# Early stage of a two-layer adaLN kernel: finer turns of seven streams, and squarings of one side with a transpose

## The chip, the cores and the metric

One Trainium2 chip, all eight cores. Each core computes its share of the output (one batch element and half of its tokens) from its own copy of the weights; the cores exchange nothing. The time is in device microseconds, that of the slowest core.

## The reference

The reference is two transformer blocks with adaptive layer norm, float32 throughout. Each block derives six vectors from a condition: shift, scale and gate for its two halves. What is computed in the stage that the change touches is the first half of block 0, the products that need no token, and the matrix exponentials of block 1:

```
h = layernorm(x) * (1 + ca) + sa                   # modulation from silu(c) @ wmod0
p = h @ proj_w + proj_b                            # three groups of 128 columns
v = p[0]
for stage in 0, 1:                                 # long convolution by rfft
    v = irfft(rfft(v) * rfft(filter[stage])) * p[stage + 1]
x = x + ga * v
h = layernorm(x) * (1 + cb) + sb                   # input of the expert lookup and its dense part
...
for i in 0, 1, 2:                                  # in block 1's mixture of experts
    moe_out = moe_out @ expm(gens[i])              # gens antisymmetric, 128 x 128
```

Behind this stage come the product-key expert lookup of block 0, differential attention with 16 heads and a mixture of eight experts.

## The kernel before

The kernel is written with one instruction stream per engine and semaphores between them. Each engine has a program of named parts (functions under `@part`), and one order (`whole_order`) calls the parts by name; every engine runs those of its own in that order, so the order of the calls is the order in each engine's queue. In the names of the profile TensorE is PE, VectorE DVE, ScalarE ACT and GpSimd POOL.

The early stage is told by four streams, each a generator that yields between turns: c, the convolution (`convolution_order`); s, the set-up (`setup_order`: modulation of both blocks, the filters' spectra, constants, key products); r, the rotations (`rotations_order`: the three matrix exponentials); w, the splits of weights into a high and a low part (`weights_order`). The string `EARLY_TURNS` is written by hand, one letter a turn:

```
EARLY_TURNS = """
    csrrccrcsrccsrswcrcswrcsrcsrscrsccrcrcrcrcrcrcrcccc"""
```

The convolution: statistics of x on VectorE (`norm_statistics`), a power on GpSimd (`norm_power`), the rows (`norm_rows`, L1892), a transpose on TensorE (`norm_turn`, L936), scale and shift on ScalarE into hT0 (`norm_scale`, L1360), four projections (`project`, L945) with a sum of the bias each on VectorE (`keep_projection`, L1900), then twice: two folds on VectorE (`fold_halves`, L1908 and L1909), a spectrum of 16 matmul records on TensorE (`spectrum`, L953), its copy on ScalarE, four operations that multiply by the filter on VectorE (`filtered`, L1915 to L1919), an inversion of 16 records (`invert`, L963), and two sums and a product (`convolved`, L1925 to L1928). Then the residual (L1934, L1936), and the second norm, whose output hT feeds the main stage. A float32 matmul shows as two records, a transpose as one.

The exponentials: a Taylor series of the scaled generators (`products_of` 1 to 4 on TensorE, `square`, `cube`, `middle_terms`, `whole_series` on VectorE, `lower_terms` on GpSimd), kept as X and its transpose side by side (side 0 and 1) less the identity, then eleven squarings (`square_again`, L891, and `keep_square`, L1869), each for three matrices: both sides by a matmul, and 2X + XX by one VectorE operation over 256 columns. `add_identity` (L1874) closes them; five whole squarings (`square_whole`, L898) follow inside the main stage, `ff_main`, whose first matmul is L1019.

On GpSimd lie the constants (`select_constants`: eight rank_ident and sel_x), the low part of Wv (`low_values`, wv_lo, four sums over 512 columns) and that of the first query and key pairs (`low_early_pairs`, four sums over 384 columns). SP issues all transfers in one queue in the order of its program.

## Time and profile before

| | us |
|---|---|
| profiled execution, its own time | 278.96 |
| its span, first to last instruction, slowest core | 277.7 |
| spans of the eight cores | 273.6 to 277.7 |
| timed runs | 277.19, 288.15, 290.19 |
| median of the timed runs | 288.15 |
| TensorE busy in the span | 239.4 |
| VectorE busy | 179.9 |
| ScalarE busy | 144.4 |
| GpSimd busy | 116.7 |

The span is what the profile's views cover; the execution's own time holds 1.26 more around it. Busy times of matmuls are modelled, since matmuls are pipelined. All rows below are of the slowest core of the profiled execution.

### The profile page before, as it was taken

Reading aid. Unit: us, or ns where it says so; the run is one execution under the profiler, and the core shown is the slowest. Engines: PE = TensorE matmul, PEld = TensorE weight load, DVE = VectorE, ACT = ScalarE, POOL = GpSimd, SP = SyncE. Lnnn points to the kernel's source line nnn. Section 1 sums busy time; section 2 is a strip of 40 time slices with the busy share of each in tenths; the row PEclk is TensorE's granted clock in tenths of the full one; section 3 lists DMA queues with packets and bytes.
Section 4 is the critical chain, followed back from the end, with each engine's and each line's share of the span. In section 5 each row is a group of like instructions: output and inputs, shape, how many; then the busy total and the mean of one; then the engine's idle time right before and its main releaser. Section 6 shows DMA issues by size and latency. Waiting matters only on the chain.

```text
span 277.7 us, 5083 instructions; the slowest of 8 cores (273.6 to 277.7 us)
## 1 busy us (share of the span) xinstructions
PE 239.4 (86%) x1698; PEld 169.5 (61%) x1698; DVE 179.9 (65%) x645; ACT 144.4 (52%) x337; POOL 116.7 (42%) x183
## 2 busy tenths in 40 slices
PE   0499589695989999689798989999999999988992
PEld 0489489685655655356575545556555555766991
DVE  3267458679698999968652665646556565327566
ACT  2101532200674596496757687688767566406810
POOL 1049926001032333663711355586688543503601
PEclk9999779979999999999989999999999999999799
DMA  7999993000000000000000000000000310000000
GB/s 143 180 317 252 309 300 111 2 0 0 2 1 0 4 1 1 0 2 0 0 0 2 0 0 5 0 2 2 0 1 4 93 62 2 0 2 2 0 2 19
DMA packets 7658, 12.67 MB, mean 46 GB/s; under 512 B 592, under 2 KB 5584, under 8 KB 7248
## 3 DMA queue, kind: packets, MB, share of 16 engines
q1 hardware_dynamic: 7632, 12.35, 16.4%
q8 instruction: 14, 0.23, 0.4%
q14 instruction: 12, 0.10, 0.1%
HBM read 12.21 MB, written 0.13 MB: 44 GB/s over the span
## 4 chain that ended last, share of the span: by engine, by line
PE 62%; DVE 18%; issue 5%; ACT 5%; POOL 4%; DMA 4%; SPq 1%; DVEq 0%; POOLq 0%; ACTq 0%
PE bank L1209 8%; PE bank L1177 8%; PE ranks L1193 7%; PE bank L1140 5%; DMA xm_b<-in_gens 4%; PE bank L1157 3%; PE bank L1131 3%; PE ranks L891 2%; PE bank L1019 2%; PE bank L953 2%; PE bank L963 2%; PE bank L853 2%; PE ranks L883 2%; DVE prob L1996 2%; PE bank L1224 2%
## 5 line engine op out<-in xcount | busy, mean ns | idle before, releaser
L1716 POOL TENSOR_SCALAR prb<-prb,rnorm,map_scale 128x512 f32<-128x512 f32 (+3 forms) x64 | 38.2, 609 | 31.8 <-DVE rnorm L2116 31.5
L1521 ACT ACTIVATE prb<-prb,negmax 128x512 f32<-128x512 f32 (+3 forms) x64 | 35.2, 553 | 9.6 <-DVE negmax L2107 9.6
L2107 DVE CUSTOM_DVE_ANT_0 prb<-bank,mask 128x512 f32<-128x512 f32 (+3 forms) x64 | 28.7, 486 | 15.6 <-PE bank L1177 15.4
L1177 PE MATMUL bank<-kT,qT 64*64 64x512 f32 (+3 forms) x256 | 24.6, 454 | 0.3 <-issue 0.3
L1193 PE MATMUL ranks<-ident,prb 128*128 128x128 f32 x160 | 24.0, 281 | 0.8 <-ACT prbT L1535 0.7
L2129 DVE COPY prbT<-ranks 128x512 f32<-128x512 f32 (+1 forms) x16 | 10.0, 625 | 21.6 <-PE ranks L1193 21.6
L1193 PEld LDWEIGHTS ranks<-ident,prb 128*128 128x128 f32 x160 | 17.4, 140 | 6.6 <-issue 3.7
L1019 PE MATMUL bank<-mpair,hT 128*128 128x512 f32 x32 | 16.6, 621 | 2.4 <-ACT prob L1402 1.6
L1869 DVE SCALAR_TENSOR_TENSOR xm_e<-xm_e,ranks 128x256 f32<-128x256 f32 x22 | 8.8, 418 | 12.0 <-PE ranks L891 11.9
L891 PE MATMUL ranks<-xm_e 128*128 128x128 f32 x88 | 12.8, 291 | 3.1 <-DVE xm_e L1869 3.1
L1209 PE MATMUL bank<-prbT,vv 128*64 128x192 f32 (+2 forms) x192 | 15.4, 285 | 0.0
L1209 PEld LDWEIGHTS bank<-prbT,vv 128*64 128x64 f32 x192 | 9.8, 136 | 7.7 <-issue 7.2
L891 PEld LDWEIGHTS ranks<-xm_e 128*128 128x128 f32 x88 | 11.7, 205 | 4.0 <-DVE xm_e L1869 3.5
L1639 POOL TENSOR_TENSOR rstd<-rstd,minus_half 128x4 f32<-128x4 f32 x2 | 2.1, 1026 | 24.5 <-DVE rstd L1886 24.5
L1402 ACT ACTIVATE prob<-bank,negbest 128x512 f32<-128x512 f32 x16 | 10.7, 682 | 2.9 <-PE bank L1019 2.9
L1521 ACT ACTIVATION_READ_ACCUMULATOR prb<-prb,negmax 128x1 f32 x64 | 12.1, 189 | 0.0
L1996 DVE SCALAR_TENSOR_TENSOR prob<-ranks,prob 128x1024 f32<-128x1024 f32 x8 | 9.7, 1213 | 2.2 <-PE ranks L1013 2.2
L1360 ACT ACTIVATE hT<-bank,modT 128x512 f32<-128x512 f32 x2 | 1.6, 778 | 17.6 <-PE bank L936 9.6
L1177 PEld LDWEIGHTS bank<-kT,qT 64*64 64x64 f32 x256 | 6.7, 131 | 6.2 <-issue 6.2
L1535 ACT ACTIVATE prbT<-ranks 128x512 f32<-128x512 f32 (+1 forms) x16 | 8.6, 537 | 3.5 <-PE ranks L1193 3.4
L1419 ACT ACTIVATE prob<-prob,rsum 128x512 f32<-128x512 f32 x16 | 10.3, 708 | 0.0
L2003 DVE TENSOR_TENSOR prob<-prob,bank 128x1024 f32<-128x1024 f32 x8 | 9.8, 1221 | 0.1
(332 smaller groups left out, 638.1 us busy)
## 6 DMA issues: line engine op xcount, KB each, us to landing
wv<-in_Wv SPq DMA_DIRECT2D x1, 1024.0 KB, 13.3
wq<-in_Wq SPq DMA_DIRECT2D x1, 1024.0 KB, 18.1
wk<-in_Wk SPq DMA_DIRECT2D x1, 1024.0 KB, 21.2
ew<-in_ew SPq DMA_DIRECT2D x1, 1024.0 KB, 9.4
ew2T<-in_ew2T SPq DMA_DIRECT2D x1, 1024.0 KB, 7.1
wmod<-in_wmod SPq DMA_DIRECT2D x2, 384.0 KB, 13.2
c_filt_sb<-in_c_filt SPq DMA_DIRECT2D x1, 768.0 KB, 10.8
c_fwd_sb<-in_c_fwd SPq DMA_DIRECT2D x1, 512.0 KB, 10.6
```

The costliest lines, as they stand in the source:

```text
L891: last = T.matmul(product(i)[:, side, :], xe[:, i, 1 - side, :], xe[:, i, side, :], start=True, stop=True)
L1019: T.matmul(LOGIT[h % 2][:, :], tokens(n), mpair[:, h, :, :].rearrange("p i j -> p (i j)"), start=True, stop=True).then_inc(ff_logit, 1)
L1140: last = T.matmul(bank[at][:, :], w[:, m, g, :], h[:, :], start=(k == 0), stop=(k == 2))
L1177: last = T.matmul(scores_at(n, i)[BLOCK * m:BLOCK * m + BLOCK, :], qT[g % 2][head, m, b, :], kT[g % 2][head, m, 0:(b + 1) * P], start=True ...
L1193: last = T.transpose(turned_at(b, i)[:, kc * P:(kc + 1) * P], prb[b][:, i, kc * P:(kc + 1) * P], ident[:, :])
L1209: last = T.matmul(MIXED[DH * i:DH * i + DH, kc * BLOCK:BLOCKS * BLOCK], vv[kc][:, 2 * g + i, m, :], turned_tile(g, kc, i, m), start=(kc == ...
L1402: A.activation(prob[n % 3][:, h, :], LOGIT[h % 2][:, :], ACT.Exp, bias=negbest[n % 2][:, h:h + 1]).then_inc(ff_prob, 1)
L1419: last = A.activation(prob[n % 3][:, h, :], prob[n % 3][:, h, :], ACT.Silu, scale=rsum[n][:, h:h + 1])
L1521: A.activation(v, v, ACT.Exp, scale=-1.0, bias=negmax[b][:, i:i + 1], accum_out=rowsum[b][:, i:i + 1]).then_inc(at_exp, 1)
L1716: last = G.tensor_scalar(prb[b][:, i, :], prb[b][:, i, :], rnorm[b][:, i:i + 1], map_scale[:, 0:1], ALU.mult, ALU.mult)
L1996: V.scalar_tensor_tensor(p, ranks[:, :].rearrange("p (h e) -> p h e", h=2), 2.0 * TOP, p, ALU.is_ge, ALU.mult).then_inc(ff_mask, 1)
L2107: V.tensor_tensor_reduce(prb[b][:, i, :], scores_at(n, i), mask[:, at_mask:at_mask + width], -DH ** -0.5, LARGEST, ALU.add, ALU.min, negma ...
```

## The change

The early stage's order is written in finer turns: most parts that shared a turn get one of their own, and `pair_keys`, the constants and the lambdas become streams p, k and l, so that seven streams are interleaved by a new string. The convolution goes first: after the first norm only two of the six modulation columns of block 0 are made (`modulate(0)`, `keep_modulation(0)`, into bank 3), the other four in a part `modulate_rest` behind the projections. The four projections write four banks (4 to 7) and don't wait for each other. The key products move ahead of the modulation's rows, and `gate_factor`, a new GpSimd part, multiplies the last projection group by the gate, so that `residual` is one sum; `convolved(1)` waits for it.

The transfers: c_fwd is issued ahead of the generators (xb); behind c_inv SP waits until c_fwd has landed; then w_q, keysT, the long row and wmod1 come ahead of Wv, Wq and Wk.

Each early squaring computes side 0 only: one matmul and one VectorE operation over 128 columns per matrix, then a transpose of the new side 0 on TensorE and a copy by ScalarE into side 1 (`keep_square` on ScalarE, new semaphores sq_half and sq_turned). On TensorE the three transposes follow the three matmuls directly.

```diff
@@ -385,18 +385,19 @@
             SP.dma_start(wmod[0], a["wmod0"]).then_inc(mod0_in, 16)
             SP.dma_start(proj_w, a["proj_w"]).then_inc(proj_in, 16)
             SP.dma_start(row[:, 0:BIASES], a["rows"][0:1, 0:BIASES].broadcast_to([P, BIASES])).then_inc(bias_in, 16)
+            SP.dma_start(c_fwd, a["c_fwd"].rearrange("p (c r) -> p c r", c=TAPS // P)).then_inc(fwd_in, 16)
             SP.dma_start(xb, a["gens2"].rearrange("p (i t d) -> p i t d", i=NROT, t=2)).then_inc(rot_in, 16)
-            SP.dma_start(c_fwd, a["c_fwd"].rearrange("p (c r) -> p c r", c=TAPS // P)).then_inc(fwd_in, 16)
             SP.dma_start(taps, a["filter"].rearrange("p (o c d) -> p o c d", o=ORDER, c=TAPS // P)).then_inc(filt_in, 16)
             SP.dma_start(c_filt, a["c_filt"].rearrange("p (m c r) -> p m c r", m=3, c=TAPS // P)).then_inc(filt_in, 16)
             SP.dma_start(c_inv, a["c_inv"].rearrange("p (c t) -> p c t", c=S // P)).then_inc(inv_in, 16)
+            SP.wait_ge(fwd_in, 16)
+            SP.dma_start(w_q, a["W_q"].rearrange("p (c d) -> p c d", c=4)).then_inc(keys_in, 16)
+            SP.dma_start(keysT, a["keysT"].rearrange("p (c k) -> p c k", c=4)).then_inc(keys_in, 16)
+            SP.dma_start(row[:, BIASES:ROW_LEN], a["rows"][0:1, BIASES:ROW_LEN].broadcast_to([P, ROW_LEN - BIASES])).then_inc(row_in, 16)
+            SP.dma_start(wmod[1], a["wmod1"]).then_inc(mod1_in, 16)
             SP.dma_start(wv[:, :, :, :], a["Wv"].rearrange("d (h m c) -> d h m c", h=H1, m=2)).then_inc(wv_in, 16)
-            SP.dma_start(row[:, BIASES:ROW_LEN], a["rows"][0:1, BIASES:ROW_LEN].broadcast_to([P, ROW_LEN - BIASES])).then_inc(row_in, 16)
             SP.dma_start(wq[:, :, :, :], a["Wq"].rearrange("d (m g c) -> d m g c", m=2, g=PAIRS)).then_inc(qk_in, 16)
             SP.dma_start(wk[:, :, :, :], a["Wk"].rearrange("d (m g c) -> d m g c", m=2, g=PAIRS)).then_inc(qk_in, 16)
-            SP.dma_start(wmod[1], a["wmod1"]).then_inc(mod1_in, 16)
-            SP.dma_start(w_q, a["W_q"].rearrange("p (c d) -> p c d", c=4)).then_inc(keys_in, 16)
-            SP.dma_start(keysT, a["keysT"].rearrange("p (c k) -> p c k", c=4)).then_inc(keys_in, 16)
             SP.dma_start(w_up[:, :], a["W_upT"]).then_inc(ff_in, 16)
             SP.dma_start(w_down[:, :, :], a["W_downT"].rearrange("(c p) d -> p c d", p=P)).then_inc(ff_in, 16)
             SP.dma_start(downT[:, :], a["downT"]).then_inc(ff_in, 16)
...
@@ -422,34 +423,53 @@
             do("modulate", 0)
             do("keep_modulation", 0)
             yield
+            do("modulate_rest")
+            yield
+            do("keep_rest")
+            yield
             for o in range(ORDER):
                 do("filter_spectrum", o)
                 do("keep_filter", o)
                 yield
-            do("clear_constants")
-            do("select_constants")
+            do("key_products")
+            do("keep_key_products")
             yield
             do("spread_modulation", 0)
             do("keep_rows", 0)
             yield
-            do("lambdas")
+            do("gate_factor")
             yield
             do("modulate", 1)
+            yield
             do("keep_modulation", 1)
-            do("whole_lambda")
             yield
             do("spread_modulation", 1)
             do("keep_rows", 1)
             yield
-            do("key_products")
-            do("keep_key_products")
+
+        def pairs_order(do):
+            do("pair_keys")
+            yield
+
+        def constants_order(do):
+            do("clear_constants")
+            yield
+            do("select_constants")
+            yield
+
+        def lambda_order(do):
+            do("lambdas")
+            yield
+            do("whole_lambda")
             yield
 
         def weights_order(do):
             do("high_values")
+            yield
             do("low_values")
             yield
             do("high_early_pairs")
+            yield
             do("low_early_pairs")
             yield
 
...
@@ -457,16 +477,21 @@
             do("scale_generators")
             yield
             do("products_of", 1)
+            yield
             do("square")
+            yield
             do("lower_terms")
             yield
             do("products_of", 2)
+            yield
             do("cube")
             yield
             do("products_of", 3)
+            yield
             do("middle_terms")
             yield
             do("products_of", 4)
+            yield
             do("whole_series")
             yield
             for k in range(SQUARINGS - WHOLE_SQUARINGS):
...
@@ -486,16 +511,16 @@
             yield
             for t in range(NT):
                 do("project", t)
+                yield
                 do("keep_projection", t)
                 yield
             for o in range(ORDER):
                 do("fold_halves", o)
+                yield
...
@@ -512,14 +538,17 @@
             do("norm_scale", 1)
             yield
             do("sim_ahead", 0)
+            yield
             do("up_ahead", 0)
             yield
             do("first_pairs")
             yield
             do("up_ahead", 1)
+            yield
             do("sim_ahead", 1)
             yield
             do("up_ahead", 2)
+            yield
             do("up_ahead", 3)
             yield
             do("first_best")
...
@@ -703,11 +732,13 @@
 
 
         EARLY_TURNS = """
-            csrrccrcsrccsrswcrcswrcsrcsrscrsccrcrcrcrcrcrcrcccc"""
+            cscccccccccsrrccssrrclrsckkrrsrrsccrwcwrsscrwcsprcscrcrrcrcr
+            clrwcccccrccrcr"""
 
         def whole_order(do):
             do("begin")
-            in_turn(EARLY_TURNS, c=convolution_order(do), s=setup_order(do), r=rotations_order(do), w=weights_order(do))
+            in_turn(EARLY_TURNS, c=convolution_order(do), s=setup_order(do), r=rotations_order(do), w=weights_order(do),
+                    p=pairs_order(do), k=constants_order(do), l=lambda_order(do))
             do("ff_main")
             heads = [mixture_head(do, s) for s in range(SLOTS)]
             for _ in attention_order(do):
...
@@ -835,9 +866,15 @@
                 if l == 0:
                     T.wait_ge(small_done, 1)
                 else:
-                    T.wait_ge(filt_kept, ORDER)
-                for s in range(6):
-                    last = T.matmul(MS[0][:, s:s + 1], wmod[l][:, s * D:(s + 1) * D], silT[:, l:l + 1], start=True, stop=True)
+                    T.wait_ge(msim_kept, 1)
+                for s in range(6) if l else range(2):
+                    last = T.matmul(MS[1 - l][:, s:s + 1], wmod[l][:, s * D:(s + 1) * D], silT[:, l:l + 1], start=True, stop=True)
+                last.then_inc(mod_ps, 1)
+
+            @part
+            def modulate_rest():
+                for s in range(2, 6):
+                    last = T.matmul(MS[0][:, s:s + 1], wmod[0][:, s * D:(s + 1) * D], silT[:, 0:1], start=True, stop=True)
                 last.then_inc(mod_ps, 1)
 
             @part
...
@@ -865,7 +902,7 @@
             @part
             def key_products():
                 T.wait_ge(keys_in, KEYS_IN)
-                T.wait_ge(rows_kept, 2)
+                T.wait_ge(filt_kept, ORDER)
                 for ph in range(2):
                     for h in range(PH):
...
@@ -878,6 +915,8 @@
             def products_of(n):
                 left, right = ((xb, xb), (xb2, xb), (xb3, xp), (xb3, xe))[n - 1]
                 T.wait_ge(xm_ready, n)
+                if n == 1:
+                    T.wait_ge(cv_pv, NT)
                 for i in range(NROT):
                     for side in range(2):
                         last = T.matmul(product(i)[:, side, :], left[:, i, 1 - side, :], right[:, i, side, :], start=True, stop=True)
@@ -887,9 +926,10 @@
             def square_again(k):
                 for i in range(NROT):
                     T.wait_ge(sq_kept, NROT * k + i + 1)
-                    for side in range(2):
-                        last = T.matmul(product(i)[:, side, :], xe[:, i, 1 - side, :], xe[:, i, side, :], start=True, stop=True)
-                    last.then_inc(sq_ps, 1)
+                    T.matmul(product(i)[:, 0, :], xe[:, i, 1, :], xe[:, i, 0, :], start=True, stop=True).then_inc(xm_ps, 1)
+                for i in range(NROT):
+                    T.wait_ge(sq_half, NROT * k + i + 1)
+                    T.transpose(product(i)[:, 1, :], xe[:, i, 0, :], ident[:, :]).then_inc(sq_turned, 1)
 
             def square_whole(k):
                 T.wait_ge(whole_kept, k + 1)
...
@@ -931,7 +971,7 @@
                 T.wait_ge(ln_hat, k + 1)
                 T.wait_ge(ident_in, 16)
                 if k:
-                    T.wait_ge(msim_kept, 1)
+                    T.wait_ge(rows_kept, 2)
                 for t in range(NT):
                     last = T.transpose((CONV[0], AHEAD[0])[k][:, t * P:(t + 1) * P], (xhat, hat)[k][:, t, :], ident[:, :])
                 last.then_inc(ln_ps, 1)
@@ -940,9 +980,7 @@
             def project(t):
                 T.wait_ge(ln_h, 1)
                 T.wait_ge(proj_in, 16)
-                if t >= 2:
-                    T.wait_ge(cv_pv, t - 1)
-                T.matmul(CONV[t % 2][:, 0:3 * D], hT0[:, t * P:(t + 1) * P], proj_w[:, :], start=True, stop=True).then_inc(cv_proj, 1)
+                T.matmul(bank[4 + t][:, 0:3 * D], hT0[:, t * P:(t + 1) * P], proj_w[:, :], start=True, stop=True).then_inc(cv_proj, 1)
 
             @part
             def spectrum(o):
...
@@ -1295,6 +1333,12 @@
                 A.activation(silT[:, :], cT, ACT.Silu).then_inc(small_done, 1)
 
             @part
+            def keep_square(k):
+                for i in range(NROT):
+                    A.wait_ge(sq_turned, NROT * k + i + 1)
+                    A.activation(xe[:, i, 1, :], product(i)[:, 1, :], ACT.Copy).then_inc(sq_kept, 1)
+
+            @part
             def keep_filter(o):
                 A.wait_ge(filt_ps, o + 1)
                 A.activation(filt[:, o, 0:2, :, :].rearrange("p f c d -> p (f c d)"), MS[1][:, :], ACT.Copy)
...
@@ -1634,6 +1678,12 @@
                 G.tensor_tensor(flat(xb), flat(xb), flat(xt), ALU.add).then_inc(xm_terms, 1)
 
             @part
+            def gate_factor():
+                G.wait_ge(cv_pv, NT)
+                G.wait_ge(rows_kept, 1)
+                G.tensor_tensor(pv[:, :, ORDER, :], pv[:, :, ORDER, :], rows(modB[0][:, 0, :]), ALU.mult).then_inc(cv_gated, 1)
+
+            @part
             def norm_power(k):
                 G.wait_ge(ln_var, k + 1)
                 G.tensor_tensor(rstd[:, :], rstd[:, :], minus_half[:, :], ALU.pow).then_inc(ln_rstd, 1)
...
@@ -1778,13 +1828,27 @@
 
             @part
             def keep_modulation(l):
-                V.wait_ge(mod_ps, l + 1)
-                dve.did(V.tensor_copy(modT[l][:, :], MS[0][:, 0:6]))
+                if l:
+                    V.wait_ge(mod_ps, 3)
+                    whole_modulation(1, slice(0, 6))
+                else:
+                    V.wait_ge(mod_ps, 1)
+                    V.tensor_scalar(modT[0][:, 1:2], MS[1][:, 1:2], 1.0, None, ALU.add)
+                    V.tensor_copy(modT[0][:, 0:1], MS[1][:, 0:1]).then_inc(mod_kept, 1)
+
+            @part
+            def keep_rest():
+                V.wait_ge(mod_ps, 2)
+                whole_modulation(0, slice(2, 6))
+
+            def whole_modulation(l, columns):
+                dve.did(V.tensor_copy(modT[l][:, columns], MS[0][:, columns]))
                 dve.settle()
                 g = modT[l][:, 2::3]
                 dve.did(V.tensor_scalar(gate_sign[:, :], g, 0.0, 2.0, ALU.is_ge, ALU.mult))
                 dve.did(V.tensor_scalar(gate_neg[:, :], g, -1.0, 0.25, ALU.mult, ALU.max))
-                dve.did(V.tensor_scalar(modT[l][:, 1::3], modT[l][:, 1::3], 1.0, None, ALU.add))
+                shifted = modT[l][:, 1::3] if l else modT[l][:, 4:5]
+                dve.did(V.tensor_scalar(shifted, shifted, 1.0, None, ALU.add))
                 dve.settle()
                 dve.did(V.tensor_tensor(g, g, gate_neg[:, :], ALU.max))
                 dve.settle()
...
@@ -1865,8 +1929,8 @@
             @part
             def keep_square(k):
                 for i in range(NROT):
-                    V.wait_ge(sq_ps, NROT * k + i + 1)
-                    V.scalar_tensor_tensor(xe[:, i, :, :], xe[:, i, :, :], 2.0, product(i), ALU.mult, ALU.add).then_inc(sq_kept, 1)
+                    V.wait_ge(xm_ps, 4 * NROT + NROT * k + i + 1)
+                    V.scalar_tensor_tensor(xe[:, i, 0, :], xe[:, i, 0, :], 2.0, product(i)[:, 0, :], ALU.mult, ALU.add).then_inc(sq_half, 1)
 
             @part
             def add_identity():
...
@@ -1925,15 +1989,14 @@
                 dve.did(V.tensor_tensor(spec[:, 0, :, :], spec_t[:, 0, :, :], odd, ALU.add))
                 dve.did(V.tensor_tensor(spec[:, 1, :, :], spec_t[:, 0, :, :], odd, ALU.subtract))
                 dve.settle()
+                if o + 1 == ORDER:
+                    V.wait_ge(cv_gated, 1)
                 dve.did(V.tensor_tensor(pv[:, :, o + 1, :], spec.rearrange("p h t d -> p (h t) d"), pv[:, :, o + 1, :], ALU.mult))
 
             @part
             def residual():
-                V.wait_ge(rows_kept, 1)
-                dve.settle()
-                dve.did(V.tensor_tensor(pv[:, :, 0, :], pv[:, :, ORDER, :], rows(modB[0][:, 0, :]), ALU.mult))
-                dve.settle()
-                V.tensor_tensor(x[:, :, :], x[:, :, :], pv[:, :, 0, :], ALU.add).then_inc(cv_done, 1)
+                dve.settle()
+                V.tensor_tensor(x[:, :, :], x[:, :, :], pv[:, :, ORDER, :], ALU.add).then_inc(cv_done, 1)
                 V.wait_ge(cv_done, 1)
 
 
```

## Rows read from the trace of the kernel before

**Rows 1.** Windows: stretch; length; PE, PEld, DVE, ACT, POOL busy; clock; DMA share, GB/s.

```profile
30.00:78.00 48.00, 37.75 (x253) 33.16 (x254) 34.92 (x111) 14.51 (x26) 11.98 (x12) 0.89 0.29 90
```

**Rows 2.** Chain of waits, three pieces: start, length, what.

```profile
3.51 9.79 DMA xm_b<-in_gens
...
77.89 1.96 PE bank L1019 x4
...
80.70 1.34 PE bank L898 x12
```

**Rows 3.** Timeline of the opening: start, length, engine, line, operation, count.

```profile
8.23 2.56 PE L840 MATMUL bank<-silT,wmod 128*128 128x1 f32 x12
...
10.63 0.44 SPq L394 DMA_DIRECT2D row<-in_rows  x1
...
11.83 0.78 ACT L1360 ACTIVATE hT<-bank,modT 128x512 f32<-128x512 f32 x1 [7.98 <-DVE modT L1791]
...
16.66 1.49 PE L945 MATMUL bank<-proj_w,hT 128*128 128x384 f32 x2
```

**Rows 4.** Timeline of TensorE: a spectrum twice, products of a squaring, four transposes.

```profile
32.80 3.78 PE L953 MATMUL bank<-fold,c_fwd_sb 128*128 128x128 f32 x16 [3.30 <-DVE fold L1909]
...
49.74 2.05 PE L953 MATMUL bank<-fold,c_fwd_sb 128*128 128x128 f32 x16 [0.99 <-DVE fold L1909]
...
60.49 1.06 PE L891 MATMUL ranks<-xm_e 128*128 128x128 f32 x8
...
68.67 0.66 PE L936 MATMUL bank<-ident,hat 128*128 128x128 f32 x4 [0.34 <-DVE hat L1892]
```

**Rows 5.** Timeline of the second convolution and the second norm.

```profile
53.51 0.68 DVE L1915 TENSOR_TENSOR spec_o<-spec,filt 128x512 f32<-128x512 f32 x1
...
55.17 0.42 DVE L1919 TENSOR_TENSOR spec_o<-spec_o,spec_t 128x256 f32<-128x256 f32 x1
...
55.64 3.68 PE L963 MATMUL bank<-spec_o,c_inv_sb 128*128 128x128 f32 x16 [1.47 <-DVE spec_o L1919]
...
61.81 0.69 DVE L1928 TENSOR_TENSOR pv<-spec,pv 128x512 f32<-128x512 f32 x1
...
67.50 1.12 DVE L1892 TENSOR_SCALAR hat<-x,mv,rstd 128x128 f32<-128x128 f32 x4 [0.17 <-POOL rstd L1639]
```

**Rows 6.** DMA issues: what, queue, count, KB, us from issue to landing.

```profile
row<-in_rows SPq DMA_DIRECT2D x1, 452.5 KB, 15.2
```

**Rows 7.** Timeline of VectorE at two places: the first folds, two residuals.

```profile
30.61 0.73 DVE L1908 TENSOR_TENSOR fold<-pv 128x256 f32<-128x256 f32 x1
31.26 1.48 DVE L1909 TENSOR_TENSOR fold<-pv 128x256 f32<-128x256 f32 x1
...
120.64 1.29 DVE L2010 TENSOR_TENSOR x<-x,gated 128x128 f32<-128x128 f32 x1
...
131.75 0.29 DVE L2010 TENSOR_TENSOR x<-x,gated 128x128 f32<-128x128 f32 x1
```

**Rows 8.** Timeline of GpSimd: constants, the values' split, a sum of heads.

```profile
26.31 2.81 POOL L1588 TENSOR_SCALAR rank_ident<-ident 128x128 bf16<-128x128 f32 x8
29.17 1.89 POOL L1590 CAST sel_x<-ident 128x2048 bf16<-128x2048 f32 x1
31.14 5.19 POOL L1619 TENSOR_TENSOR wv_lo<-wv,wv_hi 128x512 fp32r<-128x512 f32 x4
...
120.50 1.28 POOL L1684 TENSOR_TENSOR prob<-prob 128x512 f32<-128x512 f32 x1
```

**Rows 9.** Groups of VectorE in the first 80 us: count, busy us, mean ns.

```profile
L1869 DVE SCALAR_TENSOR_TENSOR xm_e<-xm_e,ranks 128x256 f32<-128x256 f32 x22 | 8.8, 418 | 12.0 <-PE ranks L891 11.9
```

**Rows 10.** Timeline of ScalarE: the key products' four copies.

```profile
54.21 0.79 ACT L1314 ACTIVATE msim<-bank 128x128 f32<-128x128 f32 x4 [1.79 <-PE bank L873]
```

**Rows 11.** Windows of TensorE: stretch; length; busy, records; granted clock; DMA share, GB/s.

```profile
32.00:38.00 6.00, 5.20 (x24) 0.50 0.95 310
...
62.00:68.00 6.00, 2.88 (x23) 1.00 0.00 0
```

20 lines of the change are left out of this document (10 added, 10 removed).

## The prediction

> **What bounds the kernel now.** I read the windows first. From 30 to 78 us TensorE is busy 37.75 of 48 us and VectorE 34.92 [rows 1]: neither is full, so the order of the turns and the waits set this stage. The chain of waits says where it starts and ends: it opens with the generators' transfer, landing at 3.51 + 9.79 = 13.30, and reaches the main stage's first matmul at 77.89 [rows 2]; the convolution's first fold starts only at 30.61 [rows 7]. The opening's timeline says why: TensorE makes the modulation's six columns at 8.23 to 10.79, ScalarE writes hT at 11.83, and yet the first projection starts at 16.66 [rows 3], because the generators' first products stand ahead of it in TensorE's queue. Everything behind 78 us is untouched; the forecast is how far 77.89 moves, plus what the new order does to the first steps behind it. The profiled execution took 278.96 us: its span of 277.7 and 1.26 around it. The runs' median is 288.15, 9.2 above it, but their lowest is 277.19; the sum is made against 278.96.
>
> **The opening.** Only two of six columns precede hT: 4 of 12 records at 0.21 end at 9.15, two small VectorE operations follow (six of them lay in the 1.04 between 10.79 and 11.83, so some 0.35), then the 0.78 of ScalarE, and the first projection starts at about 10.35, not 16.66 [rows 3]. Four projections in four banks need no wait on each other: two records took 1.49 [rows 3], so eight take up to 6.0, less when the clock rises on the way: the last sum lands near 15.6. The generators now follow the 512 KB of c_fwd; at 310 GB/s [rows 11] that is 1.7 us: at most 15.0. Their scaling stands on VectorE between the last sum and the fold. First fold: 16.2, between 15.2 (clock up early) and 17. **Lead: 14.4 us.**
>
> **To the second filter product.** From there TensorE's queue holds 164 records ahead of the second filtered product: products 4 x 12, spectra 2 x 16, filters 2 x 24, one inversion 16, keys 16, spread 4. Eight records go in 1.06, sixteen in 2.05 [rows 4], some 0.115 each: 18.9 us, and with the first squaring (1.06, below) and two waits of 0.5 and 0.8 for VectorE some 20.9: the product can start at 37.1. The trace of before has it at 53.51 [rows 5]. **Lead: 16.4.** Its inputs are in: ScalarE's Exp table load lies in a gap; the row with the lambdas' input landed at 10.63 + 15.2 = 25.8 [rows 3, 6]; it is now ahead of the megabyte of wv (-3.4) and behind 384 KB of keys (+1.3), so I put it at 23.7, against 26.7 when VectorE asks for it. If it came late, VectorE would stand with cube, the middle terms and the first convolution behind it, and ScalarE with the second filter: 1 us per us. The lower terms, constants and splits that move here lie beside TensorE.
>
> **Where the lead shrinks first: VectorE behind GpSimd.** An operation of VectorE with two SBUF inputs waits for a GpSimd operation in progress: x + gated is 0.29 alone and 1.29 when it starts 0.14 behind a GpSimd sum of 1.28; the two folds, of a size that takes 0.42 [rows 9], took 0.73 and 1.48 behind sel_x and the first wv_lo, and GpSimd got in between the two [rows 7, 8]. In the new order GpSimd ends its last sum of the series at about 31.5 (104 of the records are out by 28.7, so VectorE's cube is kept at 28.9; its middle term goes first, 0.9, then GpSimd's 1.7) and goes on without pause: iotas and casts 1.4, rank_ident 2.81, sel_x 1.89, VectorE's own turns in between 1.1, so till 38.7; then four wv_lo, 5.19 in all [rows 8], and the gate's product. The second filtered product's four operations, 2.1 us in all from 53.51 to 55.59 [rows 5], start inside sel_x and then alternate with three wv_lo of 1.3: 1.6 + 2.1 + 3.9, less overlaps of 0.1, end at 44.3. The other end: not blocked, 39.2. I take 44.3: the fold's rows show just this pair of engines taking turns. **Lead: 11.3.** The Trainium skill, "SBUF — State Buffer", section "SBUF: two separate sides", calls this pair of ports an exclusive lock held for the whole instruction by whoever starts first. By that rule it is open who is first at each change of hands; should VectorE keep the pair for two operations in a row, the end would be nearer 41.7.
>
> The first split's four operations meet lower_terms the same way (1.4 us), and the second fold meets the iotas (0.8); both are in the 37.1.
>
> **Squaring.** Old: 12 records on TensorE (12 x 0.11 = 1.34) and three 128x256 sums of 0.42 [rows 9]. New: 6 records (0.67) and 3 transposes, which the hat's four, 0.66 in all [rows 4], price at 0.13 each: 1.06. VectorE's sum halves to about 0.29, the row for 128x128 [rows 7]. ScalarE copies three 128x128 tiles; four took 0.79 [rows 10], so 0.6. TensorE saves 0.28 and VectorE some 0.45 a squaring, 3 and 5 over eleven. But one matrix now goes through product 0.39, sum 0.29, transpose 0.28, copy 0.28 and four hand-overs of 0.05 (the inversion at 55.64 starts 0.05 behind the sum that ends at 55.59 [rows 5]), 1.4 us, where it was 0.61 + 0.42 + 0.1 = 1.1; and the transposes add a wait: they stand in TensorE's queue right behind the products, so whatever is ahead of the sum on VectorE holds all of TensorE. Between 0 (VectorE idle) and its longest block.
>
> That bites at once: the second squaring's transposes wait for the filtered product, TensorE stands from 39.3 to 44.6. The clock then falls as it did before 32.8, when 16 records of the same kind took 3.78 against 2.05 [rows 4], at 0.50 from 32 to 38 us [rows 11]. From 44.3: transposes 1.0, inversion 3.7 (as the one at 55.64 [rows 5]), the third squaring's products and sums 1.7 (pair_keys hides under the inversion), two sums of the convolution 0.75: the last product of the convolution at 51.4, against 61.81 [rows 5]. **Lead: 10.4.** GpSimd's gate product, 1.28 as its sum of that size [rows 8], is done by 47, so its new wait is covered by 4 us; without that cover it costs what is missing. The Trainium skill, "GPSIMD Engine Reference", section "4.1 Engine selection", gives two-input elementwise work to VectorE; kept there, it would cost 0.69 on the path instead of nothing.
>
> **The tail.** Before: 61.81 to 77.89, 16.1 us [rows 2, 5], with five squarings in its turns. Now eight: 3 x 1.06 = 3.2 more. The residual is one operation shorter: -0.7. The four row operations of the second norm, 1.12 in all [rows 5], follow the power; the early pairs' split, four GpSimd sums of 1.0 (wv_lo's 1.3 for 384 columns instead of 512 [rows 8]), now stands directly behind that power and alternates with them: 3.0 more (bounds 0 and 4). TensorE waits 3.5 us for them with the seventh squaring's transposes, and what follows runs partly at the lower clock: 0.9 (0 to 1.7). Sum 22.5: the main stage starts at 73.9. **Lead: 4.0.** There, add_identity now comes after first_code on VectorE, and the first whole squaring, at 80.70 or 2.8 behind the stage's start [rows 2], waits for it: 0.6 lost (0 to 1). Net 3.4: 278.96 - 3.4 = **275.5**.
>
> **Rivals.** (1) One of the two GpSimd collisions misses: the filtered product's is worth 5.1 and 1.6 of clock, the row operations' 3.0 and 0.9: 268.8 or 271.6. For it: a shift of 2 us lets an operation or two slip into the short rank_ident, and the power may leave VectorE ahead. Against: GpSimd's queue is solid over both places. (2) Both miss: 10.6 better, but then the gate product (ready at 47, wanted at 44.7) binds: 267. (3) Slower: the waits inside each squaring keep TensorE's clock at its lower level from 44 us on. Nine squarings (9.5) and sims, ups, turn and spread (6.5) are 16 us at full clock; doubled, with half of it beside VectorE, that is 8 more: 283.5, and up to 291. [...] For it: the clock at 0.50 after one long wait; against: from 62 to 68 us TensorE was busy 2.88 of 6 and the clock stayed at 1.00 [rows 11]. The Trainium skill, "TensorE: Matmul & The Clock Gate", section "HAM oscillation — how this bites in real kernels", tells of this: short groups between waits, each starting cold; by it this rival would be the forecast, by the row of 62 to 68 it is not. (4) The opening's gain is hidden: the row or the generators land 3 us later than I put them: 278.5.
>
> **Chances.** Forecast 0.48 (272.5 to 278), one miss 0.25, both 0.13, slower clock 0.09, late transfers 0.05. A measurement here tells about 2% from nothing, 5.6 us. Below 273.4: both, most of one miss, a little of the forecast: 0.41. Above 284.5: two thirds of the clock's: 0.06. The rest 0.53. From 267 to 280.5 all but some 0.18 is held.
>
> **What will show it.** Right: first projection near 10.4, fold near 16, second filtered product starting near 37 and lasting over 6 us, with wv_lo between its operations; TensorE idle some 5 us there; row operations over 4 us; the main stage at 73 to 75. Wrong: the filtered product or rows at their old length; more than two stretches of lower clock behind 30 us; VectorE waiting for the row; a squaring longer than 2 us where VectorE is free.

## The result, and the profile after

The changed kernel ran in 274.63 us (median of four runs, 273.95 to 275.06). Against the kernel before on the same chip the ratio is 0.9873, 95% interval 0.9840 to 0.9907: 1.3% faster, within the 2% that the forecast took for no change, and yet clear of 1 (the medians of these few runs alone give 0.989, inside the interval). In some executions one die is disturbed (288.15 and 290.19 among the four of before, whose others took 277.19 and 277.96), and ratios, times and traces here are of the others. The forecast, 275.5 from a profiled execution of 278.96, is a ratio of 0.9876. That the two ratios agree is in part luck: 277.19 and 277.96 are shorter than the profiled execution that the sum was made against, and profiled against profiled the ratio is 273.95 to 278.96, 0.982, or 1.55 us below the forecast sum. The road to it was another one, and the rows show where the two part.

The profiled execution took 273.95 us, its slowest core 4 a span of 272.6. By core the spans are 270.6 to 272.6, where they were 273.6 to 277.7. The steps on core 4, beside the forecast:

| step | forecast | measured |
|---|---|---|
| first projection starts | 10.35 | 10.55 |
| last projection's sum ends | 15.6 | 16.64 |
| first fold starts | 16.2 | 17.02 |
| second filtered product starts | 37.1 | 36.71 |
| second filtered product ends | 44.3 | 42.98 |
| convolution's last product starts | 51.4 | 49.45 |
| main stage starts | 73.9 | 70.25 |
| from there to the end of the span | 200.4 | 202.35 |

VectorE, timeline of core 4 (start, length, engine, line, operation, shapes, count, idle time before):

```profile
17.02 0.42 DVE L1972 TENSOR_TENSOR fold<-pv 128x256 f32<-128x256 f32 x1
...
36.71 1.79 DVE L1979 TENSOR_TENSOR spec_o<-spec,filt 128x512 f32<-128x512 f32 x1
38.43 1.75 DVE L1980 TENSOR_TENSOR spec_t<-spec,filt 128x512 f32<-128x512 f32 x1
40.21 1.37 DVE L1982 TENSOR_TENSOR spec_o<-spec_o,spec_t 128x256 f32<-128x256 f32 x1
41.50 1.48 DVE L1983 TENSOR_TENSOR spec_o<-spec_o,spec_t 128x256 f32<-128x256 f32 x1
...
43.68 0.45 DVE L1848 TENSOR_SCALAR gate_sign<-modT 128x2 f32<-128x2 f32 x1
44.05 0.16 DVE L1849 TENSOR_SCALAR gate_neg<-modT 128x2 f32<-128x2 f32 x1
44.12 1.25 DVE L1851 TENSOR_SCALAR modT<-modT 128x2 f32<-128x2 f32 x1
...
49.45 0.69 DVE L1994 TENSOR_TENSOR pv<-spec,pv 128x512 f32<-128x512 f32 x1
...
55.10 3.17 DVE L1956 TENSOR_SCALAR hat<-x,mv,rstd 128x128 f32<-128x128 f32 x4
...
72.41 0.93 DVE L1938 TENSOR_TENSOR xm_e<-xm_e,ident 128x768 f32<-128x768 f32 x1
```

GpSimd, the same core:

```profile
36.07 1.89 POOL L1634 CAST sel_x<-ident 128x2048 bf16<-128x2048 f32 x1
37.92 6.19 POOL L1663 TENSOR_TENSOR wv_lo<-wv,wv_hi 128x512 fp32r<-128x512 f32 x4
44.07 1.27 POOL L1684 TENSOR_TENSOR pv<-pv,modB 128x512 f32<-128x512 f32 x1
...
54.07 1.96 POOL L1648 TENSOR_TENSOR wq_lo<-wq,wq_hi 128x384 fp32r<-128x384 f32 x2
55.99 1.94 POOL L1648 TENSOR_TENSOR wk_lo<-wk,wk_hi 128x384 fp32r<-128x384 f32 x2
```

The filtered product's four operations took 0.68 and 0.42 before [rows 5]; here each first waits for the GpSimd operation that is under way, sel_x and then three wv_lo, and ends some 0.6 or 0.3 us behind it, 6.27 us in all. The four row operations, 1.12 in all before [rows 5], take 3.17 beside the early pairs' split. Even two operations on two columns, 0.16 as a rule, take 0.45 and 1.25 beside wv_lo and the gate's product.

TensorE, the same core:

```profile
10.55 5.49 PE L983 MATMUL bank<-proj_w,hT 128*128 128x384 f32 x8 [1.19 <-ACT hT L1404]
...
43.24 0.69 PE L932 MATMUL ranks<-ident,xm_e 128*128 128x128 f32 x2 [4.04 <-DVE xm_e L1933]
...
43.93 3.30 PE L1001 MATMUL bank<-spec_o,c_inv_sb 128*128 128x128 f32 x16
...
70.25 1.95 PE L1057 MATMUL bank<-mpair,hT 128*128 128x512 f32 x4
...
107.75 0.69 PE L1080 MATMUL bank<-ident,prob 128*128 128x128 f32 x4 [2.46 <-POOL prob L1741]
...
110.41 3.78 PE L1057 MATMUL bank<-mpair,hT 128*128 128x512 f32 x4
```

The first projection answers [rows 3], the main stage's first matmul [rows 2]: 70.25 against 77.89. The second squaring's transposes kept TensorE waiting 4.04 us for VectorE (forecast 5.3), and the inversion behind them went mostly at half clock, 3.30 us (forecast 3.7). The last two lines were not forecast. Behind a wait for GpSimd's sums over the heads (prob, L1741) four matmuls of the main stage's logits (L1057) take 3.78 us, against 1.95 at 70.25. Windows of three cores (stretch, length, busy PE, PEld, DVE, ACT, POOL, granted clock, DMA share, GB/s), first core 4 of the changed kernel, with the stretch of [rows 1] on top (by 78 us this kernel is well inside its main stage):

```profile
30.00:78.00 48.00, 40.10 (x252) 30.41 (x250) 40.29 (x149) 24.13 (x64) 23.57 (x31) 0.93 0.22 68
...
105.00:110.00 5.00, 2.54 (x11) 0.89 (x9) 4.96 (x20) 1.78 (x3) 3.82 (x7) 0.82 0.00 0
110.00:115.00 5.00, 5.00 (x10) 2.53 (x10) 0.78 (x2) 4.96 (x10) 2.50 (x2) 0.50 0.00 0
130.00:136.00 6.00, 4.09 (x16) 3.38 (x17) 3.61 (x6) 3.28 (x7) 2.42 (x5) 0.72 0.00 0
```

Core 1 of the changed kernel:

```profile
105.00:110.00 5.00, 2.59 (x11) 1.05 (x9) 4.96 (x22) 1.42 (x4) 4.45 (x8) 0.95 0.00 0
110.00:115.00 5.00, 5.00 (x20) 2.94 (x20) 1.42 (x3) 4.97 (x8) 2.12 (x2) 0.71 0.00 0
130.00:136.00 6.00, 4.52 (x27) 3.48 (x27) 4.49 (x9) 3.34 (x7) 1.45 (x3) 1.00 0.00 0
```

Core 7 of the kernel before, whose stage ran 7 us later:

```profile
110.00:115.00 5.00, 2.56 (x11) 1.33 (x11) 5.00 (x31) 0.95 (x3) 4.81 (x7) 1.00 0.01 2
115.00:120.00 5.00, 5.00 (x27) 3.04 (x26) 2.78 (x10) 4.53 (x8) 1.77 (x4) 1.00 0.01 3
137.00:143.00 6.00, 6.00 (x28) 4.90 (x28) 3.96 (x10) 3.81 (x8) 0.45 (x1) 0.72 0.00 0
```

TensorE did the same work around the same wait, 2.54 to 2.59 us in five. Before, the clock stayed at full speed (1.00) there on all eight cores; after, it fell to its lower level (0.50, 1.2 of 2.4 GHz) on all eight, for longer on cores 0 and 4, which had a second such stretch at 132, behind a wait of 2.0 us for hat, the normalised rows of a later norm. The kernel before was not free of this: all eight of its cores had one such stretch between 133 and 141 us, on core 7 behind that same wait for hat. On six cores the stretch has changed its place, on two there is more of it. From the main stage's first matmul to the end of the span the kernel before took 199.0 to 199.8 us on every core. After, six cores took 200.0 to 200.4, cores 0 and 4 some 202.4, and these two are the slowest. So of 7.64 us of lead on core 4 against core 7 before, some 5 arrive. Core 7 before was itself 2.1 us behind its median core at the stage's start; median against median the lead is 5.0 there and 4.2 at the end of the span.

### The profile page after: what moved, and what is told of

The parts are those of the page before. It is cut to its first block, busy times and chain, and to the rows that moved or that the text cites. A ratio compares the mean times of both kernels' runs of the same rounds, so it can differ in the third digit from the quotient of the medians.

```text
span 272.6 us, 5052 instructions; the slowest of 8 cores (270.6 to 272.6 us)
## 1 busy us (share of the span) xinstructions
PE 238.8 (88%) x1661; PEld 164.0 (60%) x1665; DVE 179.2 (66%) x646; ACT 151.6 (56%) x370; POOL 120.3 (44%) x184
## 4 chain that ended last, share of the span: by engine, by line
PE 62%; DVE 23%; issue 5%; POOL 5%; ACT 3%; DMA 1%; DVEq 0%; POOLq 0%; ACTq 0%
PE bank L1247 8%; PE bank L1215 8%; PE ranks L1231 7%; PE bank L1178 5%; PE bank L1195 3%; PE bank L1057 3%; PE bank L1169 3%; PE bank L983 2%; DVE prob L2059 2%; PE bank L1262 2%; DVE xm_e L1933 1%; PE ranks L1297 1%; PE bank L1320 1%; PE bank L991 1%; PE bank L1014 1%
## 5 line engine op out<-in xcount | busy, mean ns | idle before, releaser
L2171 DVE CUSTOM_DVE_ANT_0 prb<-bank,mask 128x512 f32<-128x512 f32 (+3 forms) x64 | 28.7, 486 | 15.6 <-PE bank L1215 15.4
L1231 PEld LDWEIGHTS ranks<-ident,prb 128*128 128x128 f32 x160 | 17.4, 141 | 6.6 <-issue 3.7
L1057 PE MATMUL bank<-mpair,hT 128*128 128x512 f32 x32 | 18.4, 681 | 0.6 <-ACT prob L1446 0.6
L1339 ACT ACTIVATE xm_e<-ranks 128x128 f32<-128x128 f32 x22 | 5.3, 276 | 14.6 <-PE ranks L932 14.4
L932 PE MATMUL ranks<-ident,xm_e 128*128 128x128 f32 x22 | 6.1, 339 | 7.5 <-DVE xm_e L1933 7.5
L1695 POOL TENSOR_TENSOR ebest<-best 128x32 f32<-128x32 f32 x4 | 1.0, 242 | 22.3 <-DVE topf L2025 22.2
L1247 PE MATMUL bank<-prbT,mpair 128*64 128x256 f32 x64 | 8.7, 391 | 1.1 <-DVE prbT L2191 1.1
L1933 DVE SCALAR_TENSOR_TENSOR xm_e<-xm_e,ranks 128x128 f32<-128x128 f32 x22 | 5.5, 284 | 5.6 <-PE ranks L929 5.5
```

The lines of the kernel that those rows point to most:

```text
L1057: T.matmul(LOGIT[h % 2][:, :], tokens(n), mpair[:, h, :, :].rearrange("p i j -> p (i j)"), start=True, stop=True).then_inc(ff_logit, 1)
L1231: last = T.transpose(turned_at(b, i)[:, kc * P:(kc + 1) * P], prb[b][:, i, kc * P:(kc + 1) * P], ident[:, :])
L1247: last = T.matmul(MIXED[DH * i:DH * i + DH, kc * BLOCK:BLOCKS * BLOCK], vv[kc][:, 2 * g + i, m, :], turned_tile(g, kc, i, m), start=(kc == ...
L2171: V.tensor_tensor_reduce(prb[b][:, i, :], scores_at(n, i), mask[:, at_mask:at_mask + width], -DH ** -0.5, LARGEST, ALU.add, ALU.min, negma ...
```

## Experiments

Theory A: VectorE, waiting behind GpSimd, holds back the early stage. Theory D: what is lost behind the stage's start is the lower clock. Letters in the quoted expectations belong to the rivals named there. Starts of the main stage are medians of the eight cores (75.8 before, 70.8 after); "rest" is from there to the end of the span. Two pairs of the runs below have the same early stage, and their medians lie 1.0 and 0.6 apart (64.9 and 65.9, 62.4 and 61.8): a smaller shift of the start decides nothing.

**Both splits later.** low_values and low_early_pairs get turns of their own behind the second norm's rows, and wait for those on GpSimd:

```
 def low_early_pairs():
     G.wait_ge(cv_prod, 1)
+    G.wait_ge(ln_hat, 2)
...
 def low_values():
+    G.wait_ge(ln_hat, 2)
     for part_of in range(4):
```

> Both low parts (Wv's and the early pairs') leave their places on GpSimd and wait until the second norm's rows are written. Theory A (VectorE stands behind GpSimd): the second filtered product shrinks from 6.27 us to about 3.3 (the rest of sel_x still holds its first operation), the inversion behind it keeps its full clock (2.05 instead of 3.30), the four row operations shrink from 3.17 to 1.12, and the main stage's first matmul moves from 70.3 to about 64; the time falls by 4 to 6 us against the changed kernel, to 0.965 to 0.973 of the kernel before. Theory B (the squarings' double wait sets the stage): the same operations get short, but TensorE then waits for squarings instead, and the main stage moves by less than 2 us.

270.27 us, ratio 0.9702 (0.9666 to 0.9737); stage at 64.9, rest 200.1 to 202.5. VectorE of core 4:

```profile
36.27 1.79 DVE L1984 TENSOR_TENSOR spec_o<-spec,filt 128x512 f32<-128x512 f32 x1
37.99 1.75 DVE L1985 TENSOR_TENSOR spec_t<-spec,filt 128x512 f32<-128x512 f32 x1
39.77 0.43 DVE L1987 TENSOR_TENSOR spec_o<-spec_o,spec_t 128x256 f32<-128x256 f32 x1
40.12 0.42 DVE L1988 TENSOR_TENSOR spec_o<-spec_o,spec_t 128x256 f32<-128x256 f32 x1
...
53.05 1.11 DVE L1961 TENSOR_SCALAR hat<-x,mv,rstd 128x128 f32<-128x128 f32 x4
```

Without wv_lo the last two operations are 0.42 again; the first two still stand behind sel_x and the gate's product. The rows are 1.11. The filtered product is 4.25 us and not the 3.3 expected, and the inversion behind it, 2.8 to 3.6, didn't keep its full clock. The stage comes 5.9 us earlier: theory A. The time falls by 4.4 only, as on the median core the rest now takes 202.35 instead of 200.3.

**One split at a time.** The same edit for low_values alone, then for low_early_pairs alone.

> Only Wv's low part moves behind the rows; the early pairs' stays behind the power. Theory A: the filtered product shrinks to about 3.3 and the inversion to 2.05, the rows stay at 3.2; main stage near 66, time 3 to 4 us below the changed kernel. Theory B: less than 1.5 us.

273.86 us, ratio 0.9813 (0.9758 to 0.9868); stage at 69.0, 1.8 earlier, but the rest takes 202.2 to 202.5 on all eight cores, and the time falls by 0.8. Theory A's sizes were missed: the stage was expected near 66 and the time 3 to 4 lower, and 0.8 lies in theory B's range. The filtered product did shrink, by 2.0 to 4.25, but the inversion behind it still took 2.95 to 3.6. Part of the stage's gain is lost behind its start.

> Only the early pairs' low part moves behind the rows. Theory A: the filtered product stays at 6.3, the rows shrink to 1.12, main stage 2.0 earlier, near 68.2, time about 2 us below the changed kernel. Theory B: the squarings around the rows take up what is freed, less than 0.7.

271.47 us, ratio 0.9741 (0.9705 to 0.9777); stage at 67.9, rest 200.2 to 201.6; the filtered product keeps its length and the rows lose their stall. So the rows' stall was worth some 2.8 us of the stage, 2.05 of it the stall itself; the stretch of half clock near 60 us, which six cores of the changed kernel had, is gone too.

**The change with the squarings of before.** Both sides by matmuls, one sum of 128x256, no transpose, no copy on ScalarE.

```
-T.matmul(product(i)[:, 0, :], xe[:, i, 1, :], xe[:, i, 0, :], start=True, stop=True).then_inc(xm_ps, 1)
...
-T.transpose(product(i)[:, 1, :], xe[:, i, 0, :], ident[:, :]).then_inc(sq_turned, 1)
+for side in range(2):
+    last = T.matmul(product(i)[:, side, :], xe[:, i, 1 - side, :], xe[:, i, side, :], start=True, stop=True)
+last.then_inc(xm_ps, 1)
```

> The changed kernel's order and transfers with the squarings of before (both sides by products, 128x256 sums, no transpose, no ScalarE copy). Theory A: the transposes' wait costs about what the shorter products save; VectorE has 0.45 us more for each of eight squarings in the tail and TensorE 0.28: main stage within 2.5 us later than 70.3. Theory B (the double wait sets the stage): main stage earlier, by up to 3 us. Theory C (the form of the squaring is where the gain comes from): main stage 4 us later or more, near that of before.

276.71 us, ratio 0.9944 (0.9918 to 0.9970). The stage starts 0.5 later, which fits theory A but is within what two runs differ by, and its first probabilities come another 1.1 later (10.65 behind the start, not 9.55). Order and transfers alone are worth 0.6%.

**The new squaring in the kernel before.** The reverse of the last diff, in the old order.

> The kernel before with one edit: a squaring's second side by a transpose and ScalarE's copy; order of the turns and transfers as before. Theory C (the form is worth the same in either order): main stage's first matmul 1.5 to 2.5 earlier than in the kernel before (74.9 to 77.5 there), time 0.6 to 0.9% less. Theory B (the form gains only where VectorE is free, and loses by the transposes' wait where it isn't: in the old order TensorE has other work between squarings): main stage within 0.7 of before, time ratio 0.997 to 1.003.

276.83 us, ratio 0.9930 (0.9878 to 0.9983); stage at 74.5, 1.3 earlier. The time is as theory C has it, the stage between the two theories and nearer to C. 0.6% for the order and 0.7% for the form add to the change's 1.3%, with intervals of 0.3 and 0.5 points to either side.

**The constants early.** On top of the later splits, zeros, identb, rank_ident, sel_x and sel_y get their turns behind the first norm, where GpSimd had nothing to do:

```
-cscccccccccsrrccssrrclrsckkrrs...
+csckkccccccccsrrccssrrclrscrrs...
...
 def clear_constants():
     G.wait_ge(ident_in, 16)
+    G.wait_ge(ln_hat, 1)
```

> The kernel with both splits behind the second norm's rows (270.3 us), and the constants of GpSimd and ScalarE (zeros, identb, rank_ident, sel) moved to the opening, behind the first norm's rows, where GpSimd had stood idle from 6.4 to 19.7 us. Theory A (VectorE stands behind GpSimd): nothing of GpSimd but the gate product is left beside the second filtered product; its four operations fall from 4.25 to 2.1-2.5 us, the inversion behind them goes at full clock (2.05 instead of 2.8-3.6), the main stage starts at 62 (61 to 63) instead of 64.9, time 267.5 (266.5 to 268.5). Theory B (the squarings' double wait sets the stage): the filtered product shortens, but TensorE's next wait takes it up; the main stage starts at 64 to 65, time 269.5 to 270.5. Against both: in the opening GpSimd's constants could hold VectorE's sums of the projections; then the first fold starts later than 17.0.

266.9 us, of two executions and so without an interval; stage at 62.3. VectorE of core 7:

```profile
36.34 0.68 DVE L1985 TENSOR_TENSOR spec_o<-spec,filt 128x512 f32<-128x512 f32 x1
36.94 0.69 DVE L1986 TENSOR_TENSOR spec_t<-spec,filt 128x512 f32<-128x512 f32 x1
37.66 0.42 DVE L1988 TENSOR_TENSOR spec_o<-spec_o,spec_t 128x256 f32<-128x256 f32 x1
38.00 0.41 DVE L1989 TENSOR_TENSOR spec_o<-spec_o,spec_t 128x256 f32<-128x256 f32 x1
```

2.07 us, and the inversion behind it 1.96 on seven of eight cores: both halves of theory A. The first fold hardly suffered: 16.75 on this core, 16.91 on the same core of the changed kernel, by the median core 0.3 later, and past 17.0 on two cores (17.2 and 17.4).

**add_identity ahead of first_code.** On top of that, the last two turns change places.

> As the run with the constants early, and add_identity ahead of first_code on VectorE again, as it was before the change. If the 0.6 us that the first probabilities lost against the stage's start come from that place in VectorE's queue: they start 8.9 to 9.0 behind the first matmul of the main stage instead of 9.5, time 0.4 to 0.6 less than that run. Rival: add_identity now waits for the last squaring's copy on ScalarE and holds first_code; then the stage's start to first probabilities stays at 9.5 or grows, time the same or up to 0.5 more.

266.57 us median, ratio 0.9556 (0.9484 to 0.9629); first probabilities 9.2 behind the stage's start instead of 9.55. Each theory has a part: 0.37 is gained, not 0.6, since the rival's wait is there too (VectorE of core 7):

```profile
64.71 0.96 DVE L1944 TENSOR_TENSOR xm_e<-xm_e,ident 128x768 f32<-128x768 f32 x1 [2.02 <-ACT xm_e L1342]
```

**Matmuls in TensorE's waits, too many.** On the kernel with later splits, identity matmuls before the head sums' transposes and, with the wait on hat moved behind them, before the second transpose of hat. Their products are overwritten.

```
+for _ in range(15):
+    T.matmul(SUMS[:, 0:P], ident[:, :], ident[:, :], start=True, stop=True)
 T.wait_ge(ff_summed, n + 1)
...
+for _ in range(15):
+    T.matmul(POST[t][:, t * P:(t + 1) * P], ident[:, :], ident[:, :], start=True, stop=True)
 T.wait_ge(po_hat, t + 1)
```

> The kernel with both splits behind the second norm's rows (270.3 us), and 15 added matmuls of 128x128 (some 0.115 us each, 1.7 in all) in each of two waits of TensorE in the main stage: the one of 2.4 us for GpSimd's head sums, 37.5 behind the stage's start, and the one of 2.0 for hat, some 60 behind it. Their products are overwritten. Theory D (the time that the stage's gain lost again is the half clock behind these waits): granted clock 1.00 through both places on all cores; from the main stage's first matmul to the end of the span 197.5 to 199 instead of 200.1 to 202.4; time 267.0 (266 to 268.5). Theory E (the clock there is off the path, or the waits have nothing to do with it): 200 to 202.4 stays, time 270 to 271; if the added matmuls hold up what follows, up to 272.

269.12 us, ratio 0.9666 (0.9605 to 0.9727); clock 1.00 at both places on all cores, rest 200.5 to 200.8. It decided little, by an error in the expectation: one such matmul is two records, so fifteen took 3.5 us (TensorE of core 0) and held up the transposes by 0.7 and the second place by 1.2:

```profile
100.22 3.51 PE L1079 MATMUL bank<-ident 128*128 128x128 f32 x30
103.58 0.60 PE L1085 MATMUL bank<-ident,prob 128*128 128x128 f32 x4
```

**Nine and seven of them.** First on the kernel with add_identity moved, then on the changed kernel itself.

> The kernel with splits late, constants early and add_identity ahead of first_code (266.6 us), and 9 added matmuls in TensorE's wait for the head sums, 7 in its wait for hat. One added matmul took two records of 0.112, 0.224 us in all, so fifteen were 3.4 us and held up what followed by 0.7 and 1.2 us; nine are 2.0 and seven 1.6, less than the waits of 2.4 and 2.0. Theory D (half clock behind the waits costs 0.6 to 2.2 us at the first place, 0.8 at the second): granted clock 1.00 at both, from the main stage's first matmul to the end 198.0 to 199.2 instead of 199.9 to 202.0, time 263 (262 to 264.5). Theory E (what the higher clock saves is lost in a wait for another engine): 200 or more stays, time 265 to 266.6. Should the lower clock come in spite of them: 200 to 202, 266.6.

263.3 us, ratio 0.9455 (0.9386 to 0.9525); clock 1.00 at both places on all cores, rest 199.0 to 199.2 instead of 199.9 to 202.1. Theory D. It is the fastest kernel of the study, 5.5% under the kernel before.

> The changed kernel with the 9 and 7 added matmuls in TensorE's two waits of the main stage and nothing else. Theory D (what the gain of the early stage lost behind the stage's start is the half clock there, beside 0.6 by add_identity's place): main stage starts at 70.1 to 71.5 as in the changed kernel, granted clock 1.00 through both places, from there to the end 199.3 to 199.8 on all cores instead of 200.0 to 202.5; time 1.0 to 2.0 under the changed kernel's 274.6, so 272.6 to 273.6, ratio 0.980 to 0.984. Theory E (the lower clock there costs nothing at the end): 200.0 to 202.5 stays, ratio 0.986 to 0.988.

271.6 us, of two executions, 3.0 under the changed kernel's median and more than theory D expected. The stage started at 69.9 to 71.7, as without the edit, and the rest took 198.7 to 199.6. TensorE of core 5:

```profile
106.78 1.95 PE L1076 MATMUL bank<-ident 128*128 128x128 f32 x16
109.06 0.66 PE L1082 MATMUL bank<-ident,prob 128*128 128x128 f32 x4 [0.33 <-POOL prob L1747]
...
110.82 1.98 PE L1057 MATMUL bank<-mpair,hT 128*128 128x512 f32 x4
```

Windows of the same core:

```profile
105.00:110.00 5.00, 4.67 (x31) 3.48 (x30) 4.96 (x26) 0.81 (x3) 4.81 (x7) 1.00 0.00 0
110.00:115.00 5.00, 5.00 (x33) 3.42 (x33) 2.52 (x7) 4.95 (x9) 1.83 (x4) 1.00 0.01 3
```

The wait for the head sums is the same, filled up to 0.33 us; the four logits behind it take 1.98 and not 3.78, and the gain stays to the end. The cores of one run tell the same: with both splits later, the rest took 200.1 on the one core with a short stretch of half clock behind the first wait, 201.7 and 201.8 on two with a longer one, and 202.3 to 202.5 on the five that had another behind the second wait.

**The transfers of before.** The changed kernel with SP's old order and no wait on SP.

> The changed kernel with the order of SP's transfers as before the change: generators ahead of c_fwd, the row behind wv, keys and second modulation behind wq and wk, no wait on SP. In the kernel before the keys landed at 35.1; the new order wants them at 29.2 to 30.6. Theory F (the transfers' order is needed by the new order of the turns): key products start at 34.5 to 36, and TensorE, with products 4 and the second fold behind them, stands 4 to 5 us; main stage's first matmul 3 to 5 later than 70.9, time 277.5 to 279.5. Theory G (what is late meets a GpSimd that has gone on: its splits are over when the second filtered product comes, so the product falls from 6.3 to about 3): most of the wait is given back, main stage 0.5 to 2 later, time 275 to 276.5.

282.2 us, of two executions: slower than the kernel before (median 278.8 on that chip). The stage starts anywhere from 70.3 to 79.2, by core, median 75.3. TensorE of core 3, the latest:

```profile
36.28 1.97 PE L909 MATMUL bank<-keysT_sb,w_q 64*128 64x64 f32 x16 [5.95 <-DMA keysT_sb<-in_keysT]
```

Theory F, with its price too small for the slowest core: the keys' landing spreads over 4.4 us between cores, and the wait (1.2 to 6.0 us) is followed by products at a lower clock on five of eight. Theory G's GpSimd didn't give it back: the filtered product still took 5.2 to 6.15 us.

**The gate's product back on VectorE.**

```
-G.tensor_tensor(pv[:, :, ORDER, :], pv[:, :, ORDER, :], rows(modB[0][:, 0, :]), ALU.mult).then_inc(cv_gated, 1)
...
+dve.did(V.tensor_tensor(pv[:, :, 0, :], pv[:, :, ORDER, :], rows(modB[0][:, 0, :]), ALU.mult))
```

> The changed kernel with the gate's product of the residual back on VectorE, behind the convolution's last product, as before the change (0.69 us on the path). Theory H (on GpSimd the product was hidden): main stage 0.5 to 0.9 later than 70.9 (median core), time 0.5 to 0.9 more than 274.6. Theory G (on GpSimd it held VectorE's small operations of the second modulation, 0.45 and 1.25 instead of 0.16, and TensorE's next squaring behind them): main stage within 0.3 of 70.9 or up to 0.7 earlier, time the same or up to 0.7 less.

Ratio 0.9883 (0.9836 to 0.9930) beside 0.9873; stage at 70.8, as in the changed kernel. VectorE of core 7:

```profile
42.88 0.45 DVE L1842 TENSOR_SCALAR gate_sign<-modT 128x2 f32<-128x2 f32 x1
...
43.32 0.15 DVE L1845 TENSOR_SCALAR modT<-modT 128x2 f32<-128x2 f32 x1
...
49.84 0.69 DVE L1992 TENSOR_TENSOR pv<-pv,modB 128x512 f32<-128x512 f32 x1
```

Its 0.69 is on the path now, but modT's small operation takes 0.15 instead of 1.25. The stage's start is as theory G has it; the two ratios differ by 0.3 us, less than either interval, so by time it is a wash.

**Not taken back by itself.** The opening (two columns of six ahead of hT, four banks) has no run of its own. That the first projection starts at 10.55 instead of 16.66 and the first fold at 17.02 instead of 30.61 stands in the traces; how much of the 0.6% for the order it gives is not shown.

## Why the prediction was right or wrong, step by step

**The step that failed is "Everything behind 78 us is untouched."** Apart from add_identity's place, which the forecast counted, nothing there changed in the code, but the clock did. The forecast gave the main stage 199.8 us plus 0.6 for add_identity, 200.4. On six cores that held, 200.0 to 200.4, as the kernel before had paid for one stretch of half clock as well. On cores 0 and 4, the slowest, it took 202.4, and with TensorE's two waits filled and nothing else changed it takes 198.7 to 199.6 on all eight. Against the median of those, 199.4, the lower clock cost some 0.8 us on six cores and 3.0 on the two slowest. These are 2.0 over the forecast, and that, with add_identity's 0.6, is why a lead of 7.6 is some 5 at the end. The 0.6 itself was right on the trace: first probabilities 9.55 behind the start, 8.96 before. That place is its cause only in part, as moving add_identity back gave 0.37.

**The early stage was 3.65 us better than forecast** on core 4 (3.1 on the median core), and with 1.95 lost behind it the two misses partly cancel: 275.5 - 3.65 + 1.95 is 273.8, measured 273.95. The opening was 0.8 late (the projections' eight records took 5.49 us and didn't quicken towards the end, which the forecast had assumed) and the queue up to the filtered product made that up: 19.7 us for 20.9. (The terms given for it, 18.9, 1.06, 0.5 and 0.8, add up to 21.3 and not to 20.9.) The filtered product's collision was right in kind and 0.9 too dear: 6.27 us, not 7.2. Lead there 12.6 against core 7 before, not 11.3. The tail was forecast at 22.5 and took 20.8: the rows' collision 2.05 instead of 3.0, and the 0.9 for the clock did not fall due on cores 0 and 4, while the six cores with a half-clock stretch near 60 did have it: their tail took 22.2, close to the 22.5. So the two cores that were spared there are the two that lost most behind the stage's start. Whether the one brings the other is not shown. Of the forecast's own signs two stayed away: the rows took 3.17 us and not over 4, and the main stage didn't start at 73 to 75.

**The alternation.** The forecast let the engines take turns one operation at a time, and the rows bear it out, 1.79, 1.75, 1.37 and 1.48 between sel_x and three wv_lo. The Trainium skill, "SBUF — State Buffer", section "SBUF: two separate sides", calls the shared ports an exclusive lock for the whole instruction; the trace agrees (wv_lo, too, was stretched, from 5.19 [rows 8] to 6.19), and its hands changed after every operation.

**The rivals.** One miss of a collision (268.8 or 271.6) and both (267) did not happen in the changed kernel; built by hand they gave 273.9, 271.5 and 266.9, so the prices were about right for the rows and for both. For the filtered product alone it is open: the run of 273.9 left half of its stall, behind sel_x and the gate's product, in place. The slower rival, squarings that keep the clock low, didn't happen: core 4's clock was 1.00 from 50 to 70 us. The Trainium skill, "TensorE: Matmul & The Clock Gate", section "HAM oscillation — how this bites in real kernels", has short groups between waits start cold. On cores 0 and 4 the tail's groups didn't; on the six others the mean clock there was 0.91, one stretch for all the waits, and the slowest cores lost their time behind two waits, of 2.5 and 2.0 us, in a stage whose code is the same. Late transfers didn't happen either. The run with the old transfers, 282 us, shows what a late one can cost; there it was the keys, where the rival named the row and the generators.

**The form of the squaring** gains what the forecast's 3 and 5 us on two engines would suggest only in part: 0.7% alone, 0.7% on top of the order. The 5 was too high to begin with: three sums of 0.42 against three of 0.29 save 0.39 a squaring, 4.3 over eleven, and not 0.45.

## What to carry to other kernels

When an early stage is moved, the clock of the stages behind it can change, though their code does not: read the granted clock behind TensorE's longest waits, on all cores, before counting a lead as a gain. Work of GpSimd has a cost by its place: the same splits and constants cost 8.5 us of this stage beside VectorE's critical operations and no delay that the rows show where VectorE had no such work. Matmuls into a buffer that is about to be overwritten can fill a wait, if they end before it does.
